# Turning and dividing a block's attention result one unit later, and moving PE's mask additions to another pair of units

### What is the reference?

```python
x = _ln(src) * (1.0 + scale) + shift
q, k, v = ...                                   # (B=4, H=16, S=512, 16) each
scores = jnp.einsum('bhqd,bhkd->bhqk', q / math.sqrt(HEAD_DIM), k)
scores = scores + attention_bias                # (4, 16, 512, 512) f32
scores = jnp.where(src_mask, -jnp.inf, scores.astype(jnp.float32))
probs = jax.nn.softmax(scores, axis=-1).astype(v.dtype)
ctx = jnp.einsum('bhqk,bhkd->bhqd', probs, v)
ctx = ctx.transpose(0, 2, 1, 3).reshape(B, S, D)
x = x + (ctx @ Wo + bo)
h = _ln(x) * g2 + beta2
ff = _gelu2(h @ W1 + b1) @ W2 + b2
return x + ff
```

### Which lines change?

The transposition of a block's result moves from 7 to 8 units after the block's end as PE counts them, and reciprocal and division from 10 to 11 as DVE counts them. PE adds the mask for pair 1 of each block (units 2 and 3) where it was pair 3 (units 6 and 7); POOL adds it for pairs 0, 2 and 3. The formula by which DVE knows how many of POOL's additions it needs follows. In the last sequence the seventh block's transposition now falls behind the loop of units, so it is written there.

```diff
-PV_AT, COPY_AT, CTX_TURN_AT, DENOM_AT, DIVIDE_AT = 4, 6, 7, 10, 10
+PV_AT, COPY_AT, CTX_TURN_AT, DENOM_AT, DIVIDE_AT = 4, 6, 8, 11, 11
...
-ON_PE = 3
+ON_PE = 1
...
         def pool_masks(b, u):
 
             blk, j, q = unit(u)
-            return b * POOL_MASKS + 3 * blk + j + 1 - 3 * FIRST_ON_PE
+            return b * POOL_MASKS + 3 * blk + j + 1 - (j > ON_PE) - 3 * FIRST_ON_PE
...
             turn(B - 1, UNITS - 2)
             turn(B - 1, UNITS - 1)
+            ctx_turn(B - 1, HALVES - 2)
             back_turn(B - 1, 0)
             pv(B - 1, HALVES - 1)
```

### What did one profiled run look like?

How to read it: one execution, slowest core, us unless ns; L and a number is a source line. 1 busy time by engine, 2 the same in 40 slices (tenths; PEclk the granted TensorE clock), 3 DMA queues, 4 the chain that set the end, 5 groups by cost and what they waited for, 6 DMA issues and landing times.

```text
span 497.3 us, 10095 instructions
## 1 busy us (share of the span) xinstructions
PE 439.0 (88%) x3357; PEld 330.0 (66%) x3390; DVE 343.0 (69%) x980; ACT 353.7 (71%) x609; POOL 293.0 (59%) x245
## 2 busy tenths in 40 slices
PE   2882899998979999898999988988999789999997
PEld 1560568765656777566678756666676677888885
DVE  5475877777857768867776887769898656364542
ACT  5274896789877668988857899887999663627170
POOL 2029094799998079999906999887695341010000
PEclk9997799999999999999999999999999999999999
DMA  7967899759998666899975689998870200000001
GB/s 246 354 221 188 226 283 316 244 187 303 330 301 261 225 188 214 264 321 310 327 243 161 215 280 300 321 326 289 259 288 1 86 0 23 21 22 21 21 23 42
DMA packets 71303, 102.58 MB, mean 206 GB/s; under 512 B 4566, under 2 KB 37846, under 8 KB 71254
## 3 DMA queue, kind: packets, MB, share of 16 engines
q1 hardware_dynamic: 70818, 101.56, 65.4%
q10 hardware_dynamic: 436, 0.39, 0.4%
HBM read 87.26 MB, written 14.68 MB: 205 GB/s over the span
## 4 chain that ended last, share of the span: by engine, by line
PE 51%; POOL 14%; ACT 12%; DVE 10%; issue 10%; DMA 1%; DVEq 0%; ACTq 0%; POOLq 0%
PE bank_t L929 9%; POOL ring L538 8%; PE bank_c L940 7%; PE bank_s L914 7%; PE bank_t L1036 6%; ACT scores L717 5%; PE bank_m L855 4%; PE bank_m L969 2%; PE bank_c L1052 2%; PE bank_m L862 2%; POOL scores L563 2%; PE bank_m L1052 2%; ACT probs L726 2%; DVE scores L1252 2%; PE bank_s L1036 2%
## 5 line engine op out<-in xcount | busy, mean ns | idle before, releaser
L1252 DVE CUSTOM_DVE_ANT_0 scores<-bank_s,ring 128x512 f32<-128x512 f32 x256 | 169.7, 685 | 64.6 <-PE bank_s L914 28.3
L717 ACT ACTIVATE scores<-scores,row_low 128x512 f32<-128x512 f32 x256 | 177.9, 720 | 44.8 <-DVE row_low L1252 42.9
L538 POOL TENSOR_TENSOR ring<-ring,mask_add 128x1024 f32<-128x1024 f32 x90 | 193.5, 2150 | 0.0
L929 PE MATMUL bank_t<-cst,scores 128*128 128x128 f32 x1024 | 154.7, 274 | 7.2 <-ACT probs L726 3.8
L929 PEld LDWEIGHTS bank_t<-cst,scores 128*128 128x128 f32 x1024 | 126.5, 142 | 41.1 <-ACT scores L717 9.3
L914 PE MATMUL bank_s<-stack_k,stack_q 96*128 96x512 bf16 x256 | 99.8, 390 | 20.1 <-DVE row_low L1252 10.0
L726 ACT ACTIVATE probs<-bank_t 128x512 f32<-128x512 f32 x160 | 93.8, 586 | 7.5 <-PE bank_t L929 7.5
L1262 DVE COPY probs<-bank_t 128x512 f32<-128x512 f32 x96 | 65.8, 686 | 0.5 <-PE bank_t L929 0.5
L940 PE MATMUL bank_c<-probs,V 128*32 128x256 f32 x1024 | 61.9, 382 | 1.5 <-issue 1.5
L914 PEld LDWEIGHTS bank_s<-stack_k,stack_q 96*128 96x128 bf16 x256 | 25.2, 98 | 41.4 <-DVE row_low L1252 24.5
L940 PEld LDWEIGHTS bank_c<-probs,V 128*32 128x32 f32 x1024 | 30.2, 109 | 23.2 <-issue 6.5
(11 more groups left out here) (138 smaller groups left out, 588.4 us busy)
## 6 DMA issues: line engine op xcount, KB each, us to landing
ring<-in_fside_Bx16xSxS SPq DMA_DIRECT2D x128, 512.0 KB, 6.7
stack_q<-term_rows SPq DMA_DIRECT2D x16, 384.0 KB, 4.6
stack_k<-term_rows SPq DMA_DIRECT2D x16, 384.0 KB, 6.2
term_rows<-parts SPq DMA_DIRECT2D x14, 384.0 KB, 5.5
term_rows<-parts SPq DMA_DIRECT2D x14, 256.0 KB, 5.3
term_rows<-parts SPq DMA_DIRECT2D x17, 128.0 KB, 5.1
probs<-in_x SPq DMA_DIRECT2D x4, 512.0 KB, 9.6
w_raw<-in_L_cond_W SPq DMA_DIRECT2D x2, 1024.0 KB, 6.8
```

What stands on the lines that cost most here:

```text
L538: pool.tensor_tensor(src, src, mask_add[:, bass.ds(b * NT + q, 2), :], ALU.add).then_inc(masked, 1)
L717: act.activation(scores[:, u % NSC, :], scores[:, u % NSC, :], ACT.Exp, scale=-1.0, bias=row_low[:, u % NSC:u % NSC + 1]).then_inc(exped, 1)
L929: mm = pe.transpose(t_bank(b, u)[:, P * k:P * k + P], scores[:, u % NSC, P * k:P * k + P], ident)
L1252: dve.tensor_tensor_reduce(out=scores[:, u % NSC, :], in0=s_bank(b, u)[:, :], in1=ring[:, slot_of(b, c), u % 4 // 2, u % 2, :], scale=-1.0 ...
```

### How long did it take before?

| what | value |
|---|---|
| median of 3 runs | 497.04 us (496.82 to 497.75) |
| profiled execution's own time | 499.12 us |
| its span in the profile | 497.3 us |
| PE busy | 439.0 us (88%) |
| PE weight load busy | 330.0 us (66%) |
| DVE busy | 343.0 us (69%) |
| ACT busy | 353.7 us (71%) |
| POOL busy | 293.0 us (59%) |
| DMA | 102.58 MB, mean 206 GB/s |
| chain that ended last | PE 51%, POOL 14%, ACT 12%, DVE 10%, issue 10% |

### What was predicted before the run?

No single engine was taken to bound it all: PE, POOL and, in one stretch, DMA were nearly full. Terms of 6, 3 and 3 us made 12, cut to 4: 493.0 us from 497.04, range 488.0 to 497.5.

### What happened to the run time?

New time over old: 0.9767, so faster.

| | before | after |
|---|---|---|
| median | 496.93 us (496.73 to 497.75, 4 runs) | 485.49 us (484.54 to 486.5, 4 runs) |
| ratio | | 0.9767, 95% interval 0.9738 to 0.9796 |
| profiled execution's own time | 499.12 us | 486.5 us |
| its span | 497.3 us | 484.7 us |

The change makes the kernel 11.4 us faster, beyond the fast end of the range. All work is as it was (PE 440.7 us busy against 439.0, DVE 343.1 against 343.0, POOL 293.0 against 293.0, 102.58 MB in both); what went is waiting.

What follows compares the result with a forecast made beforehand.

Steps and rivals of the forecast that it cites:

- The late turn: On PE, asking one unit later for the copy of a block's result removes nearly all of 7.6 us waits: 6 us at most.
- The late division: On DVE, reciprocal and division leave the unit that sums and copies; PE's 10.0 us of waits lose about a third, 3 us.
- The masks: A 0.22 us mask leaves its place between the product with V and DVE's scores: about 0.1 us in 32 blocks, 3 us.
- I keep about a third: Of 12 us removable waiting, 4 us is kept, since POOL's unchanged mask count and the bytes loaded fill much of the time.
- 12 us of removable waiting: Sum of 6 us from PE's later request for the copy, 3 us from reciprocal and division, 3 us from moved mask work.
- full at a share of 1.03: In the second stretch shown the DMA engines are full, with POOL busy 37.58 us of 40; PE's savings need slack there.
- the product with V's wait for the later division: On PE, looks small: division ends about 0.6 us after the fourth sum, while PE has 0.66 us of other work.
- the tail: At the kernel's end, time about even, since a back turn now follows the late result turn and its division.

### Why the prediction missed: the direction was right, the discount was not

**Main cause of the outcome.** The forecast was 493.0 us, and 488.0 at the fast end of its range; the kernel took 485.49. It is 11.4 us faster because two steps of a block's result no longer stand inside the loops that pass work between PE, DVE and ACT. With the two later steps alone, and the masks left as they were, the kernel took 485.06 us against 485.49 for the whole change. In these runs the kernel before took 497.2 us; with the turn alone one unit later it took 489.83, with reciprocal and division alone one unit later 490.94. That is 7.4 and 6.3 us one at a time, and 12.1 us together.

**The late turn: forecast 6 us at most, measured 7.4.** The forecast took PE's ten waits for ACT's copy of the result (7.6 us) and said that nearly all would go. All went. But the ten were not worth the same. Six, 4.61 us together, lie in the blocks that also carry the output projection, where the projection's 1.73 us and DVE's next scores queued up behind the waiting turn; with the turn alone later, five of these blocks took 1.17 to 1.19 us less each, the wait of 0.74 and the turn's 0.44, and the sixth can't be compared because the clock fell in it. The other four waits, 2.95 us, went and gave nothing: the four blocks that they lie in took 10.07, 9.15, 10.07 and 9.17 us before and 10.07, 9.17, 10.06 and 9.16 with the turn late. That the gain comes so near the 7.6 us of listed waits is luck. By the Trainium skill ("TensorE: Matmul & The Clock Gate", Step-by-step: what each phase is for) matmuls stay in program order on TensorE. The trace of the kernel before agrees, since the projection started only at 333.86 us, behind the turn at 333.43, though ACT had ended the copy of the projection's own operand at 332.00. A kernel that only put the projection ahead of the turn in the same unit, and moved nothing to another unit, took 491.45 us against 497.27: 5.8 us, against the 7.4.

**The late division: forecast 3 us, measured 6.3.** The forecast expected a third of PE's 10.0 us of waits for DVE's sums to go. With the division alone later, 5.9 us of them went (22 waits became 5). The term was mis-sized: reciprocal and division, 0.20 and 0.36 us, stood between DVE's third sum and the fourth, and the fourth sum, the score product that waits for it, the transposes, the product with V (1.86 us) and the next scores formed a loop without slack. Plain blocks of the last sequence went from 8.43 to 7.99 us, near the 7.88 that PE needs for its own work.

**The masks: forecast 3 us, measured 1.5 alone and nothing on top of the rest.** The forecast took 0.1 us off each of 32 blocks for a mask that no longer stands between the product with V and DVE's scores. With the masks alone moved the kernel took 495.74 us. The mask did leave its place, and plain blocks gained 0.43 us by it when it was moved alone, 0.11 us on top of the two later steps, as PE was by then the limit. What was missed is POOL. The count of its masks stays, but their place among its other steps does not: from the sixth of the 32 products with V to the seventh, and from the 14th to the 15th, it took 9.18 and 9.17 us with the masks moved and 7.99 without, and from the 21st to the 22nd 10.10 against 8.92. That gave the gain back: with all three parts the kernel took 485.49 us, with the masks left alone 485.06.

**The failed step: "I keep about a third".** The forecast added its three terms to 12 us of removable waiting and cut them to 4 us, because POOL and the loads fill much of the time. The kernel gave 11.4. The cut had nothing behind it but busy shares; neither POOL nor the loads held the blocks that were to gain. After the change the chain of waits through a plain block of the last sequence holds nothing but PE's own work, 7.88 us. That the uncut 12 us comes so near the 11.4 is luck too: the turn gave 7.4 us for 6, the division 6.3 for 3, the masks 1.5 alone for 3 and nothing on top of the others. In the window from 300 to 360 us PE, POOL and the loads all got faster together, first before and then after (us, busy time of PE, PEld, DVE, ACT, POOL, clock, DMA share, GB/s):

```profile
300.00:360.00 60.00, 54.02 (x486) 38.64 (x485) 47.30 (x150) 50.38 (x89) 48.35 (x42) 1.00 0.96 297
```

```profile
300.00:360.00 60.00, 59.74 (x556) 44.30 (x555) 54.02 (x173) 56.29 (x102) 54.66 (x48) 1.00 1.03 337
```

DMA share went from 0.96 to 1.03 and the bytes per second from 297 to 337 GB/s: the loads followed the faster engines. The forecast also took the DMA engines for full at a share of 1.03; from 210 to 250 us the share was 1.03, at 322 GB/s, before and after, while PE's busy time rose from 36.63 to 39.03 us of 40. The Trainium skill ("Perfetto Trace Analysis", Roofline) takes over 100% of a core's 358 GB/s of HBM as normal when only one core is active, up to about 120%; by that rule 297 GB/s left room, and the trace agrees: 337 GB/s over these 60 us, and 374 GB/s, more than the 358, in the fastest of the 40 slices of the profile after. In the first sequence, from 90 to 130 us, POOL was busy for 37.85 us of 40. With the division alone later it had 38.90 us there, and still the seventh product followed the sixth after 7.99 us in place of 8.43. A POOL that is busy but ahead of need (the ring holds five loads) holds nobody.

A part of the blocks did gain nothing, but POOL was not what held them. From the first product with V to the sixth it took 55.53 us before and 55.52 with both steps late, from the tenth to the 14th 45.20 and 45.22. PE and ACT also prepare the next sequence's projections there, and with both steps late the chain of waits from 75 to 135 us runs over PE, DVE and ACT, with no piece of POOL in it. So the discount has its place block by block, and not as one factor on the sum.

**What held of the rest.** The forecast called the product with V's wait for the later division small and the tail even. The wait did not come: in two blocks of the last sequence the division ended at 329.92 and 338.54 us and the next product with V began at 330.29 and 338.85. PE's idle time ahead of these products is 0.5 us in all, against 1.5 before. The tail is even: from the last product with V to the end of the span it is 107.3 us before (390.00 to 497.3) and 107.4 after (377.32 to 484.7).

**What stays open.** That POOL's other steps now meet another amount of mask work was read from the kernel and the traces, for the first sequence; POOL's order was not changed by itself. One at a time the two later steps give 13.7 us and together 12.1, and what they share was not looked into. Moving the masks in the last sequence alone took 483.96 us, and whether that beats the 485.06 us with the masks left alone is not settled, since its ratio to the kernel before, 0.9706 to 0.9744, overlaps 0.9738 to 0.9771.

### What carries over to other kernels?

In a software-pipelined kernel, cost a moved step by the loop of waits that it stands in, and by what queues behind it on its engine, and not by its own length; the spacing of one recurring instruction, block by block, shows at once which blocks gain. Do not discount a gain for another engine's busy share or a DMA share near 1: look block by block for a wait for that engine, and where there is none keep the gain whole. And when work moves between engines with its count unchanged, look at what it is now interleaved with: a queue in program order can fall behind through order alone.

### What did the runs show of the hardware?

- A DMA share of 0.96 was not a ceiling: with the same transfers asked for faster, it read 1.03 and 337 GB/s over 60 us, against 297 GB/s before. A share of 1.03 was also read at 322 GB/s, so the share alone does not tell the rate.
- The clock can fall in one execution and not in another at the same place. With the turn alone late, PE waited 1.91 us for DVE until 141.36 us, and from 143 to 146 us the granted clock was 0.50. In the kernel before PE waited 1.90 us at that place, until 142.84 us, and the clock from 143 to 146 us stayed at 1.00.
- The time that one load takes to land varies between executions, enough to stop PE. Between the third and the fourth sequence the load of the next keys (`stack_k`, 384 KB) took 8.8 us in the kernel before, and PE waited 0.82 us for it; 8.2 us with both steps late and the masks moved in the last sequence only, and PE waited 1.58 us; 6.3 us in the kernel after and 6.8 with the masks left alone, and PE did not wait. The 24th product with V came 9.40, 9.84, 7.87 and 7.99 us after the 23rd. So about 1 us of the 12.6 between the profiled executions before and after is this load, and not the change. The four runs of the kernel after fall into two pairs, 484.54 and 484.61, 486.36 and 486.5 us; the profiled one was of the upper pair and has a short block there (7.87 us), so this load does not explain the pairs.
